# Two-slot feature buffers in a linear-attention stage, and a weight block loaded in halves inside the last feed-forward stage

### What does this kernel compute?

```python
def second_taylor_expansion(x):                       # d = 16 per head, 8 heads
    x0 = jnp.ones(x.shape[:-1] + (1,), dtype=x.dtype)
    x2 = jnp.einsum('...i,...j->...ij', x, x) * 0.5 ** 0.5
    x2 = x2.reshape(x.shape[:-1] + (d * d,))          # 256 products
    return jnp.concatenate([x0, x, x2], axis=-1)      # 273 features
...
# layer 0, attention
q = second_taylor_expansion(q * dh ** (-0.5))
k = second_taylor_expansion(k)
kv_state = jnp.einsum('bhnd,bhne->bhde', k, v)
k_sum = jnp.sum(k, axis=2)
den = jnp.einsum('bhnd,bhd->bhn', q, k_sum)
out = jnp.einsum('bhnd,bhde->bhne', q, kv_state) / jnp.maximum(den, EPS)[..., None]
...
# layer 1, feed-forward, the last stage of the program; W1 is (4096, 1024), W2 is (1024, 4096)
h = jnp.einsum('bsd,fd->bsf', x, _ternary(W1)) + b1
h = jax.nn.gelu(h, approximate=False)
out = jnp.einsum('bsf,df->bsd', h, _ternary(W2)) + b2
...
x = x + L0_attn(xn) + L0_ffn(xn)      # layer 0; its ffn has 8 experts
x = x + L1_attn(xn) + L1_ffn(xn)      # layer 1
```

### What does the change do?

In the key loop the token to wait for is now kept per slot, so that a tile waits for the matmuls of the tile two before it. `qf2` gets two slots, and the query loop is shifted: the products of the next tile are written before the pieces of the present tile are copied out. The tiles `qT`, `kT` and `vT` are given back before the query part, and three small tiles are allocated earlier. In the last feed-forward stage `w2tb` is split into two slots of half of the columns; each slot is loaded inside the loop, for every block of tokens anew, from rows of 512 elements of `w2t_sc` (128 partitions x 32 rows), after the matmuls that used the slot last.

```diff
-                        t_kf2_used = None
+                        t_kv_par = [None, None]
                         for i in range(NT):
                             par = i % 2
-                            VE.wait(t_tok[i][1], t_tok[i][2], t_kones, t_vones, t_kf2_used)
+                            VE.wait(t_tok[i][1], t_tok[i][2], t_kones, t_vones,
+                                    t_kv_par[par])
...
-                            if i >= 1:
-                                t_kf2_used = t_kv
+                            t_kv_par[par] = t_kv
...
-                        qf2 = sbl(st, "qf2", (128, 8, 256), BF16)
+                        qf2 = sbl(st, "qf2", (128, 2, 8, 256), BF16)
...
-                            for jj in range(4):
-                                i = 4 * cch + jj
-                                VE.wait(t_tok[i][0], t_qf2_used)
+                            for jj in range(5):
+                                if jj < 4:
+                                    i = 4 * cch + jj
+                                    par = jj % 2
+                                    VE.wait(t_tok[i][0], t_qf2_used[par])
...
+                                if jj >= 1:
+                                    jp = jj - 1
+                                    par = jp % 2
+                                    TE.wait(t_qf2s[par])
+                                    for h in range(8):
+                                        for piece in range(2):
...
+                                    t_qf2_used[par] = mm.tok()
...
-                    w2tb = sbl(st, "w2tb", (128, 32, 1024), BF16)
+                    w2tb = sbl(st, "w2tb", (128, 2, 32, 512), BF16)
...
-                    t_w2t = dma(GE, ffws[1], w2tb[:], w2t_sc,
-                                deps=(tk["tern"],))
+                    t_w2use = [None, None]
...
                     for tq in range(max(1, NCH)):
                         for dch in range(2):
+                            ws = dch
+                            t_w2t = dma(GE, ffws[1 + dch], w2tb[:, ws, :, :],
+                                        w2t_sc[:, :, dch * 512:(dch + 1) * 512],
+                                        deps=(t_w2use[ws], tk["tern"]))
...
-                                        rhs=w2tb[:, fc, dch * 512:(dch + 1) * 512],
+                                        rhs=w2tb[:, ws, fc, :],
...
+                            t_w2use[ws] = mm.tok()
```

More of the change, by code:

```diff
@@ L392, in l0_attn @@
                 st_l0 = ExitStack()
-                qT = sbl(st_l0, "qT", (128, T), BF16)
-                kT = sbl(st_l0, "kT", (128, T), BF16)
-                vT = sbl(st_l0, "vT", (128, T), BF16)
                 q_aug = sbl(st_l0, "q_aug", (17, 8, T), BF16)
                 q_tok = sbl(st_l0, "q_tok", (128, NT, 128), BF16)
+                kvA = sbl(st_l0, "kvA", (17, 8, 17), BF16)
+                kvB = sbl(st_l0, "kvB", (128, 8, 17), BF16)
+                kvC = sbl(st_l0, "kvC", (128, 8, 17), BF16)
+                st_qkv = ExitStack()
+                qT = sbl(st_qkv, "qT", (128, T), BF16)
+                kT = sbl(st_qkv, "kT", (128, T), BF16)
+                vT = sbl(st_qkv, "vT", (128, T), BF16)
                 with st_l0:
@@ L421, in l0_attn @@
                         return
-                    kvA = sbl(st_l0, "kvA", (17, 8, 17), BF16)
-                    kvB = sbl(st_l0, "kvB", (128, 8, 17), BF16)
-                    kvC = sbl(st_l0, "kvC", (128, 8, 17), BF16)
                     with ExitStack() as st:
@@ L516, in l0_attn @@
                         return
+                    st_qkv.close()
                     with ExitStack() as st:
                         qsc = sbl(st, "qsc", (128, 8, 16), BF16)
-                        qf2 = sbl(st, "qf2", (128, 8, 256), BF16)
+                        qf2 = sbl(st, "qf2", (128, 2, 8, 256), BF16)
                         qf2T = sbl(st, "qf2T", (128, 2, 8, 512), BF16)
@@ L530, in l0_attn @@
                         t_dstg2 = [None, None]
+                        t_qf2_used = [mm.tok(), mm.tok()]
+                        t_qf2s = [None, None]
                         for cch in range(NCH):
@@ L533, in l0_attn @@
                             t_dens = []
-                            t_qf2_used = mm.tok()
-                            for jj in range(4):
-                                i = 4 * cch + jj
-                                VE.wait(t_tok[i][0], t_qf2_used)
[L538 to L563, removed]
@@ new lines, in l0_attn @@
+                            for jj in range(5):
[3 more added lines that the diff above has]
+                                    VE.wait(t_tok[i][0], t_qf2_used[par])
+                                    VE.raw.drain()
+                                    VE.raw.tensor_scalar(
+                                        out=qsc[:], in0=q_tok[:, i, :].rearrange(
+                                            "p (h d) -> p h d", h=8),
+                                        scalar1=TAYSC, scalar2=None, op0=OP.mult)
+                                    VE.raw.drain()
+                                    for j in range(16):
+                                        t_qf2s[par] = vv.mark(VE.raw.tensor_tensor(
+                                            out=qf2[:, par, :, j * 16:(j + 1) * 16],
+                                            in0=qsc[:],
+                                            in1=qsc[:, :, j:j + 1]
+                                            .broadcast_to([128, 8, 16]),
+                                            op=OP.mult))
+                                if jj >= 1:
[4 more added lines that the diff above has]
+                                        for piece in range(2):
+                                            bk = (h * 2 + piece) % 2
+                                            use_bank(bk)
+                                            tr = mm.mark(TE.raw.matmul(
+                                                PS[bk][:, 0:128],
+                                                lhsT=qf2[:, par, h,
+                                                         piece * 128:(piece + 1) * 128],
+                                                rhs=ident16[:], start=True, stop=True))
+                                            VE.wait(tr)
+                                            bank_free[bk] = vv.mark(VE.raw.tensor_copy(
+                                                qf2T[:, piece, h, jp * 128:(jp + 1) * 128],
+                                                PS[bk][:, 0:128]))
+                                            t_qf2T.append(bank_free[bk])
+                                    t_qf2_used[par] = mm.tok()
```

### What does the profiler show before the change?

The page is one execution under the profiler, slowest core; times in us unless marked ns, Lnnn a source line. Parts: engine busy times, 40 slices in busy tenths (PEclk is TensorE's granted clock), DMA queues, the critical chain, the costliest instruction groups (busy, mean ns, idle before and its releaser), DMA issues.

```text
span 8027.7 us, 72391 instructions; the slowest of 8 cores (7960.2 to 8027.7 us)
## 1 busy us (share of the span) xinstructions
PE 6017.3 (75%) x25392; PEld 2489.9 (31%) x25392; DVE 2373.6 (30%) x4977; ACT 1739.9 (22%) x2768; POOL 139.8 (2%) x170
## 2 busy tenths in 40 slices
PE   3354899999997886887886677965665666677599
PEld 1111344444443333333333333422211121222244
DVE  4633222222222223222223222245443432222100
ACT  1000111111111111111111111110033546477121
POOL 0000000000000000000000000000000000000000
PEclk9555899999998998998998788977876777777799
DMA  1000323223313113112212221102112020200411
GB/s 52 5 0 1 57 54 63 55 40 79 84 43 66 37 37 66 45 32 47 40 29 60 60 44 40 22 1 69 22 36 32 1 32 1 32 1 1 127 20 22
DMA packets 157005, 311.63 MB, mean 39 GB/s; under 512 B 13059, under 2 KB 54828, under 8 KB 154100
## 3 DMA queue, kind: packets, MB, share of 16 engines
q0 software_dynamic: 99712, 196.15, 14.9%
q1 hardware_dynamic: 56948, 110.85, 4.5%
HBM read 420.79 MB, written 46.14 MB: 58 GB/s over the span
## 4 chain that ended last, share of the span: by engine, by line
PE 66%; DMA 10%; DVE 9%; ACT 6%; issue 6%; DVEq 3%; SPq 0%; ACTq 0%; POOL 0%; POOLq 0%
PE pA L706 23%; PE pB L722 11%; PE pC L722 11%; ACT expT L1091 4%; PE pA L1207 3%; DMA denM<-den_stg 2%; DMA wbuf<-L_W 2%; DMA w1t_sc<-buf 2%; PE pB L1221 1%; PE pC L1221 1%; PE pD L620 1%; PE pC L1113 1%; PE pA L1082 1%; ACT h L711 1%; DVE zT L1128 1%
## 5 line engine op out<-in xcount | busy, mean ns | idle before, releaser
L706 PE MATMUL pA<-xnT,W1q 128*128 128x512 bf16 x8192 | 1824.4, 384 | 0.0
L711 ACT ACTIVATE h<-pA,b1c 128x512 bf16<-128x512 f32 x1024 | 703.9, 687 | 3728.3 <-PE pA L706 3728.3
L706 PEld LDWEIGHTS pA<-xnT,W1q 128*128 128x128 bf16 x8192 | 809.5, 99 | 988.9 <-issue 51.8
L736 DVE SCALAR_TENSOR_TENSOR acc<-pB,G,acc 128x512 f32<-128x512 f32 x512 | 384.2, 751 | 2261.7 <-PE pB L722 1655.9
L722 PE MATMUL pB<-W2q,h 128*128 128x512 bf16 x4096 | 936.8, 379 | 120.1 <-ACT h L711 120.1
L722 PE MATMUL pC<-W2q,h 128*128 128x512 bf16 x4096 | 937.6, 379 | 0.0
L722 PEld LDWEIGHTS pB<-W2q,h 128*128 128x128 bf16 x4096 | 383.4, 97 | 632.5 <-issue 201.6
L1091 ACT ACTIVATE expT<-pA,shcol 128x512 bf16<-128x512 f32 (+1 forms) x704 | 459.8, 729 | 421.0 <-PE pA L1082 359.2
L736 DVE SCALAR_TENSOR_TENSOR acc<-pC,G,acc 128x512 f32<-128x512 f32 x512 | 384.3, 751 | 549.4 <-PE pC L722 359.0
L722 PEld LDWEIGHTS pC<-W2q,h 128*128 128x128 bf16 x4096 | 390.2, 98 | 482.2 <-issue 29.0
L1098 DVE TENSOR_TENSOR expT<-expT,s_masks 128x512 bf16<-128x512 bf16 (+1 forms) x640 | 269.9, 425 | 821.9 <-ACT expT L1091 804.8
(11 more groups left out here) (253 smaller groups left out, 3593.5 us busy)
## 6 DMA issues: line engine op xcount, KB each, us to landing
W1q<-L_W POOLq DMA_DIRECT2D x32, 2048.0 KB, 17.0
W2q<-L_W POOLq DMA_DIRECT2D x32, 2048.0 KB, 34.0
wbuf<-L_W SPq DMA_DIRECT2D x32, 1024.0 KB, 11.0
wbuf<-L_W SPq DMA_DIRECT2D x32, 512.0 KB, 9.6
wbuf<-L_W SPq DMA_DIRECT2D x64, 256.0 KB, 7.1
WOb<-L_WO POOLq DMA_DIRECT2D x8, 2048.0 KB, 17.4
o<-stg POOLq DMA_DIRECT2D x64, 256.0 KB, 4.1
acc<-x SPq DMA_DIRECT2D x1, 8192.0 KB
```

Source lines behind the costliest of these rows:

```text
L706: t_p1 = mm.mark(TE.raw.matmul(PS[bk], lhsT=W1q[:, s, a, ft * 128:(ft + 1) * 128], rhs=xnT[:, a, tq * 512:(tq + 1) * 512], start=(a == 0), ...
L711: bank_free[bk] = sc.mark(SE.raw.activation(h1[:, ft, :], PS[bk], ACT.Relu, bias=b1c0[:, e, qq * 8 + ft:qq * 8 + ft + 1]))
L736: bank_free[bk] = vv.mark(VE.raw.scalar_tensor_tensor(out=aslc, in0=PS[bk], scalar=G[:, tq * 4 + ts_, e:e + 1], in1=aslc, op0=OP.mult, op1 ...
```

### What were the times without the change?

| | |
|---|---|
| time, median of 3 runs | 8001.61 us (8000.9 to 8299.83) |
| the profiled execution, its own time | 8029.3 us |
| span of its slowest core in the profile | 8027.7 us |
| TensorE busy | 6017.3 us (75%) |
| VectorE busy | 2373.6 us (30%) |
| ScalarE busy | 1739.9 us (22%) |
| GpSimd busy | 139.8 us (2%) |
| mean granted clock of TensorE on that core | 0.843 |

### Did it help?

The edit cost 0.57% of the run time.

The changed kernel takes 1.0057 times as long as the kernel before, 95% interval 1.0034 to 1.0079. On the 8001.61 us of before that is 8047 us: 46 us longer, with an interval from 27 to 63.

The account below looks back on a forecast made before the run. VectorE was taken to bound the key loop, TensorE the last stage. Savings of 33 and 6 us (-39) plus four exposed loads of 24 us (+96) gave +57 us, 8060 us, range 8025 to 8110.

Parts of the forecast that it names:

- The key loop: Key loop: a token per slot removes VectorE's 2.38 us wait for 14 tiles, 33 us off the path.
- The query loop: Query loop: only the 0.52 us before a tile's first copy goes, for 12 tiles, 6 us saved.
- The order of the loads: Last stage: second-half load stands behind four output DMAs in GpSimd's order, exposed four times; first-half loads hide under 256 matmuls.
- The price of a load: Last stage: each exposed load lands in 20 us, 24 us with issue and restart; four times, 96 us.
- The upper bound: Last-stage load: 4096 rows against WOb's 2048 in 17.4 us, so 34.8 us at most; 37 us each gives +109 us.
- The lower bound: Last-stage load: 4.2 MB takes 12.2 us at least, from w2tb's 24.4 us after w1tb; 14 us each gives +17 us.
- The restart: Last stage: TensorE restarts slowly after each exposed load; 2 us allowed, within the 24 us per load.
- The other side: Last stage: GpSimd runs ahead, reloads hide under TensorE's work, only the early stages count; 7963 us, no separate chance given.

### Why was the prediction right?

The forecast was 8060 us with a range of 8025 to 8110, and no change over 2%. The measured ratio of 1.0057 gives 8047 us. The main cause of the outcome is that the changed kernel issues the load of the second half of W2, four times, only when TensorE has run out of work: 76.0 us of waits on the mean of the cores, and 8.4 us of slow restart after them, against 40.5 us gained in the two early loops. In every block that load stands in GpSimd's order behind the four output DMAs of the first half. With both loads of a block issued at its top, and the same bytes in the same rows, the waits were gone and the kernel took 7959.65 us, against 7998.91 us for the kernel before on the same chip.

Point by point:

- **The key loop.** Forecast: the token per slot removes a wait of 2.38 us in 14 of 16 tiles, 33 us. The stage went from 103.9 to 71.9 us, within 0.1 us on every core, -32.1 us. The reason given, that the products of a tile (3.33 us) are longer than the wait they replace, is what the timeline shows: VectorE has no idle time left. The profile before had this wait on record as 33.8 us in 14 times on `ksc`.
- **The query loop.** Forecast: only the 0.52 us before the first copy of a tile goes, 12 times, 6 us, because products and copies are on the same engine. The stage went from 478.4 to 470.0 us, -8.4 us. Right in kind, a little low. Counted on one chunk of four tiles, the stretch from the first products to the first score matmul fell from 41.4 to 39.7 us, 1.8 us, which is the 1.6 us forecast and the shorter first wait of the last tile (0.32 in place of 0.52 us). The other 1.4 us of the 8.4 were not traced.
- **The order of the loads.** Forecast: the second load stands behind the four output DMAs of the first half and is exposed four times, and the first load of a block is hidden under the 256 matmuls. The trace has exactly four waits for `w2tb`, the two-slot buffer of W2, all in front of second halves, and 1 us of idle time before first halves. Moving the issue alone removed them.
- **The price of a load.** Forecast: 20 us to land, 24 us with issue and restart, 96 us for four. Measured: 17.1 us to land, 19.0 us of wait and 2.1 us of slow matmuls after it, 21 us, 84 us for four. The mis-sized term is the landing.
- **The two bounds of that term.** The upper one had a wrong reason and the lower one left a part out, so that a value between them came within 3 us is partly luck. The upper bound took the load of `WOb` (2048 rows of 1 KB, 17.4 us) and doubled it, as if rows set the time. They hardly do: with rows 32 times as long the wait fell from 19.0 to 17.8 us. The kernel shows what the bound overlooked: `L1_WO` is f32 in memory and `WOb` is bf16, so that load reads 4.19 MB to write 2.10 MB, as much read as by the new load, and the new one landed in 17.1 us. That the bytes read set both times is likely, but no run tested it. Nor did the new load move as 4096 pieces: GpSimd's queue had 8176 packets more for all eight, about 1000 each. The lower bound (12.2 us) took the difference of two landing times, each counted from its own issue. With the 0.6 us between the issues, the last 8.39 MB of that stream arrived in 25.0 us, 336 GB/s, and half of it in 12.5 us. Where two loads of 4.19 MB were issued back to back, both had landed after 30.0 us, where one alone took 17.1: the second added about 13 us, near that rate. So what the lower bound left out is the start of a lone load, some 4 to 5 us by these numbers (an estimate). In long rows, too, 4.19 MB in 15.8 us is only 265 GB/s.
- **What the pages say of it.** The Trainium skill, DMA: Bandwidth & Descriptors, Specifications, has 512 B as the smallest transfer for the full rate; rows of 1 KB cost 1.3 us in 19 here, so the trace agrees nearly. By the fit of the same page of the Trainium skill, Anatomy of one DMA (2.0 us and the bytes at 436 GB/s), the load would be 11.6 us, an estimate from its figures; in this program, which runs on all eight cores, it measured 17.1 us, and the measurement decides.
- **The restart.** The prediction allowed 2 us for it. On core 7 the granted clock was 0.54 in the 18.5 us of the wait and 0.83 in the 10 us after it, then 1.00. These are the two levels, 1.2 GHz at 0.50 and 2.4 GHz at 1.00, mixed within a window. In the trace the clock of that core was at the lower level from 7589.5 to 7610.0 us, so the first matmuls after the wait, from 7606.5 on, ran at it. The windows (start:end, length, busy us and count of TensorE's matmuls, its weight loads, VectorE, ScalarE and GpSimd, then granted clock, DMA share, GB/s):

```profile
7588.00:7606.50 18.50, 0.01 (x1) 0.04 (x2) 0.00 (x0) 0.00 (x0) 2.48 (x2) 0.54 0.77 241
7606.50:7616.50 10.00, 10.00 (x38) 4.03 (x39) 0.00 (x0) 0.59 (x1) 0.00 (x0) 0.83 0.01 2
7616.50:7626.50 10.00, 10.00 (x47) 4.32 (x45) 0.00 (x0) 0.59 (x1) 1.71 (x2) 1.00 0.32 39
```

  38 matmuls fit in the first 10 us and 47 in the next: 9 x 213 ns = 1.9 us lost. The first 32 matmuls after a wait show the same loss: 8.78 to 9.27 us on this core, against 7.07 at the full clock. The Trainium skill, TensorE: Matmul & The Clock Gate, Part 1, says that the throttled state is the default and activity releases it; these rows agree.
- **What was left out.** The load of W1 (into `w1tb`) at the start of the last stage was taken as unchanged. The wait for it was 41.6 us on the mean of the cores after and 44.2 us before, 2.6 us less, with cores differing by 6 to 7 us in either profile. The stretch from the last matmul to the end was 6.9 us after and 9.5 us before; GpSimd's last DRAIN was shorter (1.2 us against 3.9 on core 0), and why is not shown. With these two the last stage adds up: 76.0 + 8.4 - 2.6 - 2.6 = 79.2 us, against 79.6 measured.
- **The other side.** The forecast named one way to a gain, that the reloads hide under TensorE's work, with 7963 us. The kernel with both loads at the top of the block is that case, and it took 7959.65 us; the kernel with the changed early loops and the last stage of before took 7964.11 and 7965.26 us.

### What carries over to other kernels?

Splitting a buffer in two and loading each half as its slot comes free is a prefetch only if the load is issued ahead of the work it should hide under: look at what stands in front of it in the issuing engine's order, above all output DMAs that wait for the engine you want to keep busy. Here the slot of the second half had been free for the whole time of `hbuf` and of the first half, 85 us, and the load stood behind four stores. A wait that is exposed costs its landing time, the copy and issue before it, and the slow matmuls after it: 17 us became 21.

### What did the runs show that was not expected?

- The layout of a scratch tensor mattered more at the store than at the load. Stores of 512 KB landed in 4.8 to 6.1 us by core (medians) with runs of 4 KB and in 7.0 to 7.3 us with runs of 1 KB. TensorE's idle time in that stage fell by 28 us on the mean of the cores, in one profile of each kernel; the loads gained 1.3 us each.
- Two loads of 4.19 MB issued back to back had both landed 30.0 us after the issue of the first, with TensorE at 213 ns a matmul and a granted clock of 1.00 all the while: DMA traffic of 251 GB/s did not slow its matmuls.
- A load of 4.19 MB alone arrives at 265 GB/s or less by its landing time, where the second part of a 17 MB stream arrived at 336 GB/s.
